# A threshold search on replicated route weights, 15 candidates a round, in a remade order

### What does this kernel compute?

```python
x = x + circuit_scale(_ln_c(x), W)                   # layer 1, from channel means
t = tokens(x)                                        # 3136 tokens of 64 channels an image
t = t + moe(_ln_t(t))                                # layer 2: top 2 of 8 experts, gelu(t@W1+b1)@W2+b2
x = x + binarized_convs(_ln_c(image(t)))             # layer 3: 4 branches of 5 taps, dilation 1 and 2
v = _ln_t(tokens(x))                                 # layer 4
weights = v @ wr + br                                # one route weight a token
k = 1568                                             # half of the tokens
sel_idx = top_k(weights, k)[1][:, :k - 1]            # the TOP = 1567 largest of each image
y = (gelu(v[sel_idx] @ w1 + b1) @ w2 + b2) * weights[sel_idx]
x = tokens(x) + v + scatter(y, sel_idx)
```

### Which lines change?

1. The search. The route product's weights are replicated over 32 columns, 16 for each image, so that one matmul a chunk puts the route weights of both images on 32 partitions in rows; ACT copies them to a tile of 128 partitions x 2 x 448. Each partition tries one candidate of its image, 15 candidates (4 bits) a round, and a round is one DVE comparison with sum over 896 elements. PE adds the counts of the four partition groups and compares in PSUM. Keys are kept as integers that order as the floats do, so there is no sign step: 8 rounds of 4 bits in place of the sign, one of 4 and nine of 3. At the end the threshold is transposed (border) and the rows are transposed back to columns (columns) for the mask, whose part is as before.
2. The order. All planned times are new, with other orders of conv, fup, fdown, rlog and out.
3. Idle matmuls: 38 in the order in place of 51, and 8 ahead of the first piece.
4. Norms: rstd is no longer a ring; four of them (layer 1, chunks 1, 3, 5; layer 2, chunk 0) are done as exp(-log(v)/2) on ACT with one Newton step on DVE in place of POOL's power.
5. Weight broadcasts come in four transfers of two experts for each half instead of two of four; two more half banks take layer 1's first products; one small DVE step of the circuit is dropped.

```diff
+TRIES = P // SEGS // IMG
-SQ_RING, VS_RING, NT_RING, G_RING, TMP_RING = 2, 4, 3, 4, 3
+SQ_RING, NT_RING, G_RING, TMP_RING = 2, 3, 4, 3
+IDLE_FIRST = 8
-FIRST_BITS, DIGIT_BITS = 4, 3
-DIGITS = [(31 - FIRST_BITS, FIRST_BITS)] + [(b, DIGIT_BITS) for b in range(31 - FIRST_BITS - DIGIT_BITS, -1, -DIGIT_BITS)]
+DIGITS = list(range(32 - DIGIT_BITS, -1, -DIGIT_BITS))
...
     "rlog": {
-        (0,): 178.78, (1,): 193.43, (2,): 206.38, (3,): 198.42, (4,): 203.71, (5,): 211.67, (6,): 216.78,
+        (0,): 178.72, (1,): 171.59, (2,): 176.74, (3,): 192.79, (4,): 198.86, (5,): 204.93, (6,): 211.6,
...
-EARLY_T, EARLY_N, OUT_BANKS = ("T", "Z0", "Z1", "O0"), ("N", "O1"), ("T", "N", "Z0", "Z1")
+EARLY_T, EARLY_N, OUT_BANKS = ("T", "Z0", "Z1", "O0", "Z0b", "Z1b"), ("N", "O1"), ("T", "N", "Z0", "Z1")
...
+                elif name == "guess":
+                    act.activation(LN[:, k, :], VS[:, layer - 1, k, :], ACT.Ln).then_inc(s_log, 1)
+                    act.wait_ge(s_log, place("guess", layer, k) + 1)
+                    act.activation(RS[:, layer - 1, k, :], LN[:, k, :], ACT.Exp, scale=-0.5).then_inc(s_guess, 1)
...
+                elif name == "rlog_read":
+                    act.activation(WR[rows, k % SLOTS, :], B["N"][rows, 0:T], ACT.Identity,
+                                   bias=col["br"][rows, 0:1]).then_inc(s_free["N"], 1)
...
+            for _ in range(IDLE_FIRST):
+                pe.matmul(B["O1"][:, 0:T], IDLE[:, 0:P], IDLE[:, :], start=True, stop=True)
...
-                    for j in range(TILES):
-                        last = pe.matmul(B["N"][0:TL, 2 * j:2 * j + 2], tile(XH4, k, j), col["route"], start=True, stop=True)
-                    last.then_inc(s_full["N"], 1)
+                    q = k // SLOTS
+                    pe.matmul(B["N"][32 * q:32 * q + 32, 0:T], col["route"], chunk(XH4, k), start=True, stop=True).then_inc(s_full["N"], 1)
...
+                    near = B["N"][:, 0:IMG * TRIES]
+                    pe.matmul(near, col["other"][0:IMG + 1, :], col["image"][0:IMG + 1, :], start=True, stop=False)
+                    pe.wait_ge(s_cnt, d + 1)
+                    pe.matmul(near, CNT[:, 0:1].to_broadcast([P, P]), col["pick"], start=False, stop=True).then_inc(s_full["N"], 1)
...
+                    else:
+                        link(dve.scalar_tensor_tensor(BASE[:, 3:4], DIGIT[:, :], DIGITS[d - 1], BASE[:, 1:2], ALU.logical_shift_left,
+                                                      ALU.bitwise_xor))
+                    dve.tensor_scalar(HIT[:, :, :].rearrange("p s t -> p (s t)"), WR[:, :, :].rearrange("p s t -> p (s t)"),
+                                      BASE[:, 3:4].bitcast(F32), None, ALU.is_ge, ALU.add, accum_out=CNT[:, :]).then_inc(s_cnt, 1)
...
+                    bank_read(dve.tensor_scalar(ENOUGH[:, :], B["N"][:, 0:IMG * TRIES], float(TOP), None, ALU.is_ge, ALU.add,
+                                                accum_out=BASE[:, 2:3].bitcast(F32)), "digit_count", d)
+                    link(dve.tensor_copy(DIGIT[:, :], BASE[:, 2:3].bitcast(F32)))
```

More of the change, by code:

```diff
@@ L33 @@
 CO = C // 4
+SEGS, SLOTS = 4, 2
+assert SEGS * SLOTS >= CHUNKS
+TRIES = P // SEGS // IMG
+DIGIT_BITS = 4
+assert 1 << DIGIT_BITS == TRIES
 HALO = 4
@@ L91, in const_tables @@
     late["circ"], late["norm"] = circ, norm
+    tried, of = p % TRIES, p // TRIES % IMG
+    column = np.arange(IMG * TRIES)
+    late["tried"] = np.maximum(tried, 1)
+    late["pick"] = (of[:, None] == column // TRIES) * (tried[:, None] == column % TRIES) * (tried[:, None] > 0) * 1.0
+    late["other"] = np.concatenate([(of[None, :] != np.arange(IMG)[:, None]) * -FAR, np.full((1, P), -FAR)])
+    late["image"] = np.concatenate([column[None, :] // TRIES == np.arange(IMG)[:, None], column[None, :] % TRIES == 0]) * 1.0
     return table(EARLY_COLS, early), table(LATE_COLS, late)
@@ L96 @@
 GATE_OF = {k: g for g, chunks in enumerate(GATES) for k in chunks}
-FIRST_BITS, DIGIT_BITS = 4, 3
-DIGITS = [(31 - FIRST_BITS, FIRST_BITS)] + [(b, DIGIT_BITS) for b in range(31 - FIRST_BITS - DIGIT_BITS, -1, -DIGIT_BITS)]
-assert sum(n for _, n in DIGITS) == 31
+DIGITS = list(range(32 - DIGIT_BITS, -1, -DIGIT_BITS))
+NEVER = -3.4028234e38
+FAR = 1e6
 TIMETABLE = {
     "acc": {
[8 rows of a table removed]
[8 rows of a table added]
     },
     "back": {
[4 rows of a table removed]
[4 rows of a table added]
+    },
+    "border": {
+        (): 233.0,
     },
     "cast": {
-        (0, 0): 42.6, (0, 1): 48.24, (1, 0): 62.66, (1, 1): 68.3, (2, 0): 73.94, (2, 1): 79.58, (3, 0): 89.24,
-        (3, 1): 94.88, (4, 0): 100.52, (4, 1): 106.16, (5, 0): 111.8, (5, 1): 120.13, (6, 0): 127.49, (6, 1): 135.69,
[4 rows of a table added]
@@ L123 @@
     },
     "circ_pow": {
-        (): 23.6,
+        (): 22.68,
     },
     "circ_s": {
-        (): 24.25,
+        (): 23.33,
     },
     "circ_sum": {
-        (): 21.11,
+        (): 20.39,
     },
     "circ_vec": {
-        (): 22.72,
+        (): 21.8,
     },
     "circ_vec_read": {
-        (): 23.15,
+        (): 22.23,
     },
     "circ_z": {
-        (): 21.76,
+        (): 20.84,
     },
     "circ_z_read": {
-        (): 22.11,
+        (): 21.19,
+    },
+    "columns": {
+        (0,): 219.58, (1,): 214.42,
+    },
@@ L233 @@
+    "guess": {
+        (1, 1): 8.33, (1, 3): 10.45, (1, 5): 13.65, (2, 0): 27.52,
     },
     "idle": {
[7 rows of a table removed]
[6 rows of a table added]
     },
     "low": {
-        (3, 0): 113.79, (3, 1): 129.12, (3, 2): 138.48, (3, 3): 145.89, (3, 4): 150.6, (3, 5): 172.6, (3, 6): 189.88,
+        (3, 0): 121.26, (3, 1): 126.17, (3, 2): 129.6, (3, 3): 137.77, (3, 4): 156.94, (3, 5): 182.94, (3, 6): 186.19,
     },
     "mask": {
-        (): 249.18,
+        (): 235.67,
     },
     "mask_count": {
-        (): 247.82,
+        (): 234.31,
@@ L251 @@
     },
     "mask_hits": {
-        (): 246.87,
+        (): 233.35,
     },
     "mask_rest": {
-        (): 248.27,
+        (): 234.76,
     },
     "mask_ties": {
-        (): 247.81,
+        (): 234.29,
     },
     "mask_wide": {
-        (0,): 250.87, (1,): 250.23, (2,): 251.68, (3,): 253.77, (4,): 253.13, (5,): 252.32, (6,): 254.58,
+        (0,): 238.81, (1,): 241.52, (2,): 239.62, (3,): 240.26, (4,): 236.72, (5,): 237.36, (6,): 238.17,
     },
     "mulT": {
[4 rows of a table removed]
[4 rows of a table added]
     },
     "mulw": {
[8 rows of a table removed]
[8 rows of a table added]
+    },
@@ L322 @@
     },
     "split": {
-        (3, 0): 112.58, (3, 1): 127.91, (3, 2): 137.27, (3, 3): 144.68, (3, 4): 149.39, (3, 5): 171.39, (3, 6): 188.67,
+        (3, 0): 120.11, (3, 1): 124.06, (3, 2): 128.45, (3, 3): 136.62, (3, 4): 155.44, (3, 5): 181.79, (3, 6): 185.04,
     },
     "sq": {
[4 rows of a table removed]
[4 rows of a table added]
+    },
+    "steps": {
+        (): 18.69,
     },
     "store": {
-        (0,): 40.56, (1,): 60.62, (2,): 66.26, (3,): 87.2, (4,): 92.84, (5,): 98.48, (6,): 104.12,
+        (0,): 39.35, (1,): 57.06, (2,): 65.2, (3,): 89.22, (4,): 92.56, (5,): 104.06, (6,): 114.32,
@@ L405, in banks @@
             b, o = f"O{o % 2}", o + 1
+        elif name == "columns":
+            b = "T"
         elif name == "tc":
@@ L414, in banks @@
         elif name == "idle":
-            b = min(BANKS, key=lambda g: last[g])
+            b = min(BANKS[:6], key=lambda g: last[g])
             bank[s], turn[s] = b, uses[b]
@@ L475, in metaformer @@
         SQ = sb("square", [TL, SQ_RING, TOK, C + 2])
-        VS = sb("var_sum", [TL, VS_RING, TOK])
-        RS = sb("rstd", [TL, VS_RING, TOK])
+        VS = sb("var_sum", [TL, len(EPS), CHUNKS, TOK])
+        RS = sb("rstd", [TL, len(EPS), CHUNKS, TOK])
+        LN = sb("log_var", [TL, CHUNKS, TOK])
+        NW = sb("newton", [TL, TOK])
         NTK = sb("norm_tok", [TL, NT_RING, TOK * C])
@@ L500, in metaformer @@
         TK = sb("select_small", [TL, 8, 2])
-        TC = sb("select_tries", [TL, DIGIT_MAX, 2], I32)
-        TH = sb("select_hits", [TL, DIGIT_MAX, 2, NT])
-        CN = sb("select_count", [TL, DIGIT_MAX, 2])
-        TF = sb("select_enough", [TL, 2, DIGIT_MAX + 1, 2])
-        DG = sb("digits", [TL, DIGIT_MAX, 2], I32)
-        SHORT = sb("select_short", [1, DIGIT_MAX, 2])
+        CN = sb("mask_hits", [TL, 2])
+        CNT = sb("select_count", [P, 1])
+        TRY = sb("select_try", [P, 1], I32)
+        OFF = sb("select_steps", [P, len(DIGITS)], I32)
+        ENOUGH = sb("select_enough", [P, IMG * TRIES])
+        DIGIT = sb("select_digit", [P, 1], I32)
+        BASE = sb("select_base", [P, 4], I32)
         ONES = sb("ones", [TL, NT])
@@ L538, in metaformer @@
         s_rowout = [sem(f"cw_stored{q}") for q in range(2)]
-        s_cast = [[sem(f"cw_wide{q}{h}") for h in range(2)] for q in range(2)]
+        s_cast = [[sem(f"cw_wide{n}{q}") for q in range(E // 2)] for n in range(2)]
         s_out = [sem(f"out_stored{k}") for k in range(CHUNKS)]
@@ L551, in metaformer @@
```

(131 more changed lines are left out.)

142 lines of the change are left out of this document (61 added, 81 removed), and 151 rows, old and new, of the table TIMETABLE.

### Where does the old version spend its time?

How to read it: one execution, slowest core, us unless ns; L and a number is a source line. 1 busy time by engine, 2 the same in 40 slices (tenths; PEclk the granted TensorE clock), 3 DMA queues, 4 the chain that set the end, 5 groups by cost and what they waited for, 6 DMA issues and landing times.

```text
span 272.3 us, 4009 instructions; the slowest of 8 cores (265.1 to 272.3 us)
## 1 busy us (share of the span) xinstructions
PE 243.3 (89%) x1365; PEld 118.2 (43%) x1365; DVE 143.5 (53%) x331; ACT 126.9 (47%) x176; POOL 126.2 (46%) x100
## 2 busy tenths in 40 slices
PE   3866799789998869999999999999999998968883
PEld 3843466344453224223234434343645654434452
DVE  1684553169444982533447665567334222766755
ACT  2551046535554926556553666526572664400041
POOL 5880322254727364665658636786742543000013
PEclk9987558968999988999999999999999999965555
DMA  6900000930099306844355600000000000000006
GB/s 159 289 9 4 0 0 4 206 68 0 16 239 222 74 5 167 207 117 116 86 135 135 137 2 0 2 1 2 0 0 2 0 2 0 2 0 0 0 2 235
DMA packets 10450, 18.00 MB, mean 66 GB/s; under 512 B 848, under 2 KB 10176, under 8 KB 10432
## 3 DMA queue, kind: packets, MB, share of 16 engines
q1 hardware_dynamic: 10288, 17.63, 26.6%
q10 hardware_dynamic: 144, 0.13, 0.1%
HBM read 15.95 MB, written 1.81 MB: 65 GB/s over the span
## 4 chain that ended last, share of the span: by engine, by line
PE 63%; DVE 13%; issue 9%; POOL 7%; DMA 5%; ACT 1%; SPq 0%; DVEq 0%; POOLq 0%
PE up L824 19%; PE bank_O L833 16%; PE bank_T L772 8%; POOL rstd L642 6%; PE bank_O L850 4%; PE bank_O L892 4%; PE bank_N L781 3%; DMA weight_bcast<-cw_scratch 3%; PE bank_N L876 2%; PE bank_N L805 2%; DVE select_hits L1096 2%; DVE select_count L1098 2%; DVE weighted L1061 1%; DMA const_early<-early 1%; PE bank_N L860 1%
## 5 line engine op out<-in xcount | busy, mean ns | idle before, releaser
L651 POOL TENSOR_TENSOR x<-x,weighted 128x448 f32<-128x448 f32 x56 | 63.7, 1138 | 46.4 <-DVE weighted L1061 45.1
L728 ACT ACTIVATE gelu<-up,w_first 128x896 f32<-128x896 f32 x56 | 56.2, 1005 | 44.1 <-PE up L824 26.0
L642 POOL TENSOR_TENSOR rstd<-var_sum,minus_half 112x8 f32<-112x8 f32 x28 | 46.7, 1674 | 41.2 <-DVE var_sum L959 41.1
L824 PE MATMUL up<-norm,w_first 64*128 64x448 f32 x224 | 59.4, 610 | 0.7 <-ACT gelu L728 0.7
L833 PE MATMUL bank_O<-gelu,w_more 128*64 128x448 f32 x224 | 56.4, 582 | 3.0 <-DVE weighted L1061 3.0
L1061 DVE SCALAR_TENSOR_TENSOR weighted<-bank_O,w_first,weight_bcast 128x448 f32<-128x448 f32 x56 | 38.1, 682 | 36.8 <-PE bank_O L833 29.6
L959 DVE TENSOR_REDUCE var_sum<-square 112x8 f32<-112x520 f32 x28 | 19.4, 692 | 36.3 <-ACT square L683 34.2
L824 PEld LDWEIGHTS up<-norm,w_first 64*128 64x128 f32 x224 | 17.7, 191 | 28.7 <-issue 27.2
L772 PEld LDWEIGHTS bank_T<-const_early,x 128*112 128x112 f32 x168 | 22.4, 198 | 13.2 <-issue 9.2
L772 PE MATMUL bank_T<-const_early,x 128*112 128x128 f32 x168 | 26.5, 307 | 1.1 <-DVE x L1002 1.1
L683 ACT ACTIVATE square<-bank_T 112x512 f32<-112x512 f32 x23 | 13.7, 597 | 26.6 <-PE bank_T L772 26.6
(11 more groups left out here) (136 smaller groups left out, 256.9 us busy)
## 6 DMA issues: line engine op xcount, KB each, us to landing
weight_bcast<-cw_scratch SPq DMA_DIRECT2D x28, 448.0 KB, 6.7
x_in<-x SPq DMA_DIRECT2D x7, 224.0 KB, 6.3
out<-x SPq DMA_DIRECT2D x7, 224.0 KB, 2.0
w_more<-more SPq DMA_DIRECT2D x1, 611.5 KB, 9.7
w_first<-weights SPq DMA_DIRECT2D x1, 596.0 KB, 8.6
cw_scratch<-cw_rows SPq DMA_DIRECT2D x7, 28.0 KB, 6.2
const_late<-late SPq DMA_DIRECT2D x1, 132.0 KB, 7.2
const_early<-early ACTq DMA_DIRECT2D x1, 128.0 KB, 3.7
```

The costliest lines, as they stand in the source:

```text
L642: pool.tensor_tensor(RS[:, n % VS_RING, :], VS[:, n % VS_RING, :], HALF_NEG[0:TL, :], ALU.pow).then_inc(s_rs, 1)
L651: pool.tensor_tensor(chunk(X2, k), chunk(X2 if e else X1, k), TMP[:, slot(TMP_RING, "mulw", k, e), :], ALU.add).then_inc(s_acc, 1)
L728: act.activation(G[:, n % G_RING, :, :], Z[BANK[stage]][:, :, 0:T], func, bias=bias[:, e:e + 1]).then_inc(s_free[BANK[stage]], 1)
L824: last = pe.matmul(Z[BANK[stage]][:, i, 0:T], w[h, e, :], src[h, k * T:(k + 1) * T], start=True, stop=True)
```

### How fast was the old version?

| what | before |
|---|---|
| median of 3 runs | 275.25 us (274.76 to 275.33) |
| the profiled execution: its time, its span | 274.69, 272.3 us |
| spans of the 8 cores | 265.1 to 272.3 us |
| busy: PE, DVE, ACT, POOL | 89%, 53%, 47%, 46% of the span |
| on the chain that ended last: PE, DVE, issue, POOL, DMA | 63%, 13%, 9%, 7%, 5% |
| the costliest lines of that chain | up L824 19%, bank_O L833 16%, bank_T L772 8%, rstd L642 6% |

### Faster or slower?

The kernel now needs 4.5% less time.

| | before | after |
|---|---|---|
| median | 275.29 us (274.76 to 275.48, 4 runs) | 262.55 us (261.76 to 263.79, 4 runs) |
| ratio, 95% interval | | 0.9546 (0.9496 to 0.9595) |
| profiled execution: time, span | 274.69, 272.3 | 262.67, 260.9 |

The change is 4.5% faster, 12.5 us by the ratio. In some executions the cores of one die run at a lower clock and the time is longer; all ratios here leave such runs out, the medians keep them.

The account below looks back on a forecast made before the run. TensorE was taken to bound the kernel until the last route weight, with the threshold search a serial chain behind it. 275.2 - 5.4 (search) - 3.5 (ahead of it) = 266.3 us, range 261 to 271.

Parts of the forecast that it names:

- the gain ahead of it: Ahead of the search: 3.5 us counted of the 5.2 us by which the new planned times bring the last route product earlier.
- TensorE bounds the kernel until the last route weight stands: Ahead of the search: TensorE sets the time, being busy for all of 215 to 225 us.
- a round of the search takes about 2.4 us: Threshold search: comparison 1.1 us, accumulator 0.1, count 0.6, four small steps 0.65; about 2.4 a round, eight rounds 19.4.
- the search thereby saves 5.4 us: From last route weight to the step taking up the threshold: 21.5 us in place of 26.9, saving 5.4.
- the transposed threshold: End of the search: transposing the threshold, put at 0.6 us within the 21.5.
- the copy into rows with the first key: Start of the search: copy into rows put at 0.5 us; key work of the first two rounds counted separately at 1.0.
- the FFN's products are the same work: Ahead of the search: FFN work is unchanged, so remaking the order where TensorE is full gives nothing.
- 3.5 us of the 5.2 planned: Ahead of the search: planned times put the last route product 5.2 us earlier; 3.5 us of that was counted.
- the stretch from 30 to 50 us has room: Early stretch at a clock of 0.68: has room, so part of the gain ahead of the search can arise there.
- the powers that POOL is spared and the early idle matmuls act there: From 30 to 50 us: these, with the four-way broadcasts, act there; 3.5 us counted ahead of the search.
- the tail behind the mask stays: Behind the mask, to the kernel's end: no change in time.
- The slower end that was named: Fewer idle matmuls lower TensorE's clock at 30 to 50 us and halve it before the last FFN products: 277 us; slower 0.04.

### Why was the prediction right, and where it was not?

The prediction was 266.3 us with 261 to 271; the measured 262.55 lies in it. The direction held. The search gave 4.3 us of the 5.4 forecast for it, and the gain ahead of it (7.6 us on the slowest cores) was given half its size, and for a wrong reason. That the sum came out within 4 us is in part luck: the search was put too high by 1.1 us, the start became 4.9 us worse where a gain was expected, and the rest ahead of the search gave 12.5 us where 3.5 were counted for all of it.

The main cause of the measured outcome is the remade order, and the shorter search second. The new planned times, put into the kernel before with the old search, took 268.89 us (ratio 0.9754, 6.8 us of the 12.5). The new search, taken out of the change again, was worth the other 5.9 us (268.87 us without it), more than the 4.3 us between the two kernels' stretches to the mask: in the new order the old search's stretch is 31.9 to 32.1 us, and 31.1 before.

- That TensorE bounds the kernel until the last route weight stands: right. From 215 to 225 us it is busy throughout on the slowest core of both kernels.
- That a round of the search takes about 2.4 us, no shorter than before, and there are eight: right. It measured 2.36 us at full clock and 2.55 at half, with the comparison of 896 elements at 1.15 us plus its accumulator read at 0.08.
- That the search thereby saves 5.4 us: too high. From the end of the last route product to the step that takes up the transposed threshold it was 22.5 us where 21.5 was predicted, and 27.1 before, counted in the same way; the stretch to the mask went from 31.1 to 26.8 us. The mis-sized terms are the copy into rows with the first key (0.9 us for 0.5), the transposed threshold (0.8 for 0.6) and the rounds, of which some took up to 2.59 us, behind an FFN sum or with the count at half clock.
- Not foreseen: this saving needs the new order. On the old order the new search took 273.14 us, only 2.1 off. TensorE had gaps between the counts, its clock fell to half with an FFN sum still to do (3.19 us for 1.65), and the stretch from last route product to mask stayed at 31 to 32 us on six of eight cores; on the other two, where that sum was done at full clock, it was 29.2 or 29.3. In the new order four FFN half products and two sums stand ahead of and among the first four counts, and it is 26.5 to 27.0.
- That the FFN's products are the same work, so that the stretches where TensorE is full give nothing by being remade, and that 3.5 us of the 5.2 planned come through: this step failed. The last route product started 7.6 us earlier on the slowest core (229.7 and 222.1). The full stretch from the last expert sum to the last route product fell from 38.9 to 34.7 us. The work is the same in sum but not in place: two FFN half products (1.8 us) went behind the last route product, into gaps that the search's rounds leave, and two more with one chunk's route product ahead of the last expert sum. One chunk's convolution (1.5 us) came back the other way. With the old search the work put behind costs part of this again: the stretch to the mask is then some 0.9 us longer than before.
- The stretch from the first expert product to the last expert sum became shorter as well, 145.4 us for 153.7. Part of it is the clock (some 3 us between cores with and without the full clock), part the finer broadcasts (2.2 us of the time), and part the new planned times, which alone have 146.6 to 150.2 us there where 148.7 to 153.7 were before. Which piece of the order does it was not tried.
- That the stretch from 30 to 50 us has room, and that the powers that POOL is spared and the early idle matmuls act there: wrong in sign for the powers. The first expert product started at 39.1 to 42.0 us in place of 35.1 to 37.1, and the clock from 30 to 50 us was 0.57 for 0.68. With POOL's powers put back in the change the kernel took 259.65 us, 3.4 better: seven table loads of 1.28 us stand on ScalarE, and the last norm of layer 1 was done at 25.07 us with them and at 19.76 without, on the slowest core of each. The idle matmuls are worth 1.5 us (263.88 us without any). The finer broadcasts act later, at the first expert: with those of before 265.22 us, 2.2 worse, DVE waiting 5.7 to 7.2 us in place of 3.0 to 5.6. With the guesses on ScalarE, the finer broadcasts and the eight first idle matmuls added to the new planned times the kernel with the old search took 268.87 us, without them 268.89: within the intervals they cancel.
- That the tail behind the mask stays: nearly, 11.5 and 12.0 us.
- The slower end that was named has two halves. The clock from 30 to 50 us did fall below 0.68, but without idle matmuls at all it cost only 1.5 us more. The clock at half before the last FFN products are done did not happen in the change (0.97 to 1.00 from 222 to 234 us on all cores), but it is what held the search's stretch at 31 to 32 us in the run with the new search on the old order.

What stays open: how much of the 3.8 us that search and order give only together comes from the placing of the FFN pieces. With them spread among the counts as in the change, but on the old order, the stretch fell to 26.9 to 28.5 us in one profiled execution while the median (272.72 us) moved only 0.4 us.

### What carries over to other kernels?

A stretch where the bounding engine is 100% busy is not a floor: ask which of its work has to be done there, and whether a serial chain later on leaves gaps for the rest. In these runs work put into those gaps also kept the clock up, so a shorter chain and the order of what fills it are to be judged together. Before swapping a slow operation for two table functions of ScalarE, count the table loads that the build puts in, and time the chain with them.

### What did the runs show of the hardware?

- The summing comparison runs at about half the speed of a plain one: 28 elements took 0.24 us and 896 took 1.15, so 1.05 ns an element, while a plain TENSOR_SCALAR took 0.17 us for 32 elements (f16 out) and 0.33 for 320 (f32), about 0.5 ns an element.
- Ln and Exp in turn cost a table load of 1283 ns each time, though Square between them costs none.
- With two broadcasts of four experts in place of four of two, the first wait for them was 6.5 us in the mean of eight cores for 3.9, the instruction behind it started 2.3 us later, and the whole kernel took 2.2 us more. The clock from 50 to 80 us was 0.89 to 0.94 on all eight cores, for 1.00 on six of eight.
